# Attention part of the feed-forward block: rows reordered to position by batch, 32x32 tiles on TensorE, and the norms and turns moved between engines

### What does this kernel compute?

```python
def _ln(x, g, b, eps=1e-05):
    mu = jnp.mean(x, -1, keepdims=True)
    v = jnp.mean((x - mu) ** 2, -1, keepdims=True)
    return (x - mu) * jax.lax.rsqrt(v + eps) * g + b

def _mha(x, w, b, ow, ob):          # H = 4 heads of HD = 32
    L, N, _ = x.shape
    qkv = x @ w.T + b
    q, k, v = jnp.split(qkv, 3, axis=-1)
    rh = lambda t: t.reshape(L, N, H, HD).transpose(1, 2, 0, 3)
    q, k, v = (rh(q), rh(k), rh(v))
    scores = jnp.einsum('nhld,nhmd->nhlm', q, k) / np.float32(np.sqrt(HD))
    attn = jax.nn.softmax(scores, axis=-1)
    o = jnp.einsum('nhlm,nhmd->nhld', attn, v).transpose(2, 0, 1, 3).reshape(L, N, D)
    return o @ ow.T + ob
...
    h = _layernorm(x, axis=-1) * (1 + cb) + sb      # the block's input
    y1 = _ln(x + _mha(x, in_proj_w, in_proj_b, out_proj_w, out_proj_b), ln1_g, ln1_b)   # x here is h
    y2 = _ln(y1 + _moe(y1, wg, w1, b1, w2, b2), ln2_g, ln2_b)
```

### What was edited?

- The rows of a tile stand position by position: a position's 8 rows are neighbours, and the 128x128 mask is a row of 32x32 blocks. The loads, stores, modulation rows and routing masks follow that order.
- Scores are 32 matmuls of 32x32 tiles a pair (4 row groups x 4 heads x 2 tiles of rows) in place of 8 of 128x128; values likewise. The mask is added by VectorE.
- The probabilities, now 128x256 a pair, are turned in 32x32 blocks by one VectorE instruction in place of 8 TensorE transposes and a ScalarE copy.
- ScalarE applies mean and deviation of both norms (scale and bias); VectorE multiplies by the gain; GpSimd adds the shift, and computes two more small values a norm.
- The value projection's bias is folded ahead of the loop into the output bias, so v is a plain ScalarE copy; q is one copy in place of four.
- All rounds are written out; there is no hardware loop in this part. Logits and the turn of y1 come one round later.

```diff
-    x_t, out_t = tiles_of(x), tiles_of(out)
+    x_t, out_t = (a.rearrange("l (j n) d -> j n l d", n=SEG) for a in (x, out))
...
+            G = P // 32
...
+            score, top = sb1("fa_score", [P, NH, 2, 32]), sb1("fa_top", [P, NH, 2])
+            prob, probT = sb1("fa_prob", [P, NH, 2, 32]), sb1("fa_probT", [P, NH, 2, 32])
-            s_ps, probT_ps = ps1("fa_s_ps", [P, 2, 512]), ps1("fa_probT_ps", [P, 2, 512])
+            z, y1, y1T = sb1("fa_z", [P, 2, D]), sb1("fa_y1", [P, 2, 2, D]), sb1("fa_y1T", [P, 2, P])
+            s_ps = ps1("fa_s_ps", [P, NH, 512])
-            s_of, probT_of = (a[:, :, :].rearrange("p b (h t k) -> p (b h) t k", h=2, t=2) for a in (s_ps, probT_ps))
+            s_of = s_ps[:, :, 0:2 * 32].rearrange("p h (t k) -> p h t k", t=2)
...
+                    for k in range(4):
+                        sp.dma_start(consts[:, k, :], by_position(mods[M1_SHIFT2 + k])).then_inc(loaded, 16)
+                    for k, src in enumerate((upto, same_batch, batch_before, other_position)):
+                        sp.dma_start(by_batch[:, k, :], by_position(src)).then_inc(loaded, 16)
...
-                    pool.memset(qT[:, :, :, :], 0.0)
+                    pool.memset(none[:, :], 0.0)
                     pool.memset(v1[:, :, :, :, :], 1.0).then_inc(ready, 1)
                     pool.wait_ge(ready, 1)
                     pool.wait_ge(loaded, LOADS * 16)
+                    for k, dst in ((3, other_sb), (0, upto_sb), (1, same_sb), (2, before_sb)):
+                        pool.tensor_copy(dst[:, :].rearrange("p (n l) -> p n l", l=B),
+                                         by_batch[:, k, :].rearrange("p (l n) -> p n l", n=SEG)).then_inc(ordered, 1)
+                    pool.wait_ge(bias_steps, 4)
                     steps = Steps(pool, pool_steps)
                     def root(k, n):
                         mv_done[k].wait(pool, n + 1)
+                        normed_done[k].wait(pool, n)
+                        pool.tensor_tensor(negated[:, k, :], none[:, :], mv[:, k, :, 0], ALU.subtract)
                         steps.wait(steps.mark(pool.tensor_tensor(shifted[:, k, :], mv[:, k, :, 1], eps[:, :], ALU.add)))
...
+                        steps.wait(steps.mark(pool.tensor_tensor(rstd[:, k, :], shifted[:, k, :], power[:, :], ALU.pow)))
+                        rstd_done[k].mark(pool.tensor_tensor(offset[:, k, :], negated[:, k, :], rstd[:, k, :], ALU.mult))
+                    for n in range(-3, PAIRS + 2):
+                        if exists(n - 2):
+                            gained_done[1].wait(pool, n - 1)
+                            y1_stored.wait(pool, 16 * (n - 2))
+                            y1T_ps_done.wait(pool, n - 3)
+                            y1_done.mark(pool.tensor_tensor(y1[:, n % 2], scaled[:, 1], two(rows[:, 3, :]), ALU.add))
+                        if exists(n + 3):
+                            root(0, n + 3)
+                        if exists(n - 1):
+                            root(1, n - 1)
+                        if exists(n + 3):
+                            gained_done[0].wait(pool, n + 4)
+                            hT_ps_done.wait(pool, n + 3)
                             z_done.wait(pool, n - 1)
...
+                            h_done.mark(pool.tensor_tensor(h[:, :, :], scaled[:, 0], two(consts[:, 0, :]), ALU.add))
+                            h_biased_done.mark(pool.tensor_tensor(h_biased[:, (n + 3) % KEPT], scaled[:, 0], two(h_bias[:, :]), ALU.add))
...
                     act.wait_ge(ready, 1)
...
+                    act.wait_ge(ordered, 1)
+                    for g in range(G):
+                        last = act.copy(mask[group(g), :], other_sb[group(g), group(g)])
+                    last.then_inc(masked, 1)
+                    def normalise(k, n, src):
+                        rstd_done[k].wait(act, n + 1)
+                        for t in range(2):
+                            last = act.activation(scaled[:, k, t, :], src[:, t, :], ACT.Identity, bias=offset[:, k, t:t + 1],
+                                                  scale=rstd[:, k, t:t + 1])
+                        normed_done[k].mark(last)
+                    for n in range(-3, PAIRS + 4):
+                        if exists(n - 2):
+                            y1_done.wait(act, n - 2)
+                            normalise(1, n - 2, z)
+                        if exists(n - 1):
                             oT_ps_done.wait(act, n)
                             mha_ps_done.wait(act, n - 1)
                             oT_done.mark(act.copy(oT[:, :, :], oT_ps))
-                        if "A" in stages:
+                        if exists(n + 2):
                             hT_ps_done.wait(act, n + 3)
                             v_ps_done.wait(act, n + 2)
                             hT_done.mark(act.copy(hT[:, :, :], hT_ps))
-                        if "S" in stages:
+                        if exists(n + 1):
                             shifted_done.wait(act, n + 2)
-                            probT_ps_done.wait(act, n + 1)
+                            probT_done.wait(act, n + 1)
                             prob_done.mark(act.activation(prob[:, :, :, :], score[:, :, :, :], ACT.Exp, scale=SCALE))
-                        if "A" in stages:
+                        if exists(n + 3):
+                            h_biased_done.wait(act, n + 3)
+                            h_done.wait(act, n + 3)
+                            x_in[(n + 3) % RING].wait(act, 32 * ((n + 3) // RING) + 32)
+                            normalise(0, n + 3, xin[:, (n + 3) % RING])
+                        if exists(n - 3):
+                            y1T_ps_done.wait(act, n - 2)
+                            logit_ps_done.wait(act, n - 3)
+                            y1T_stored.wait(act, (n - 3) * 16)
+                            y1T_done.mark(act.copy(y1T[:, :, :], y1T_ps))
+                        if exists(n + 2):
                             qk_ps_done.wait(act, n + 3)
                             s_ps_done.wait(act, n + 2)
...
+                            for k, dst in enumerate((qT, kT)):
+                                last = act.activation(dst[:, :, :].rearrange("p t k -> p (t k)"), qk_ps[:, k, :], ACT.Identity,
+                                                      bias=in_b_sb[:, k:k + 1])
                             qk_done.mark(last)
...
+                            v_ps_done.wait(act, n + 3)
+                            o_ps_done.wait(act, n - 1)
+                            v_done.mark(act.copy(v1[:, (n + 2) % RING, :, :, 0:DH], v_ps.rearrange("p t (h d) -> p t h d", h=NH)))
...
+                    pe.wait_ge(bias_steps, 1)
+                    pe.matmul(r1_ps[:, 1, 0, :], bv[:, :], out_w_sb[:, :], start=True, stop=True).then_inc(bias_steps, 1)
+                    pe.wait_ge(bias_steps, 3)
                     def turn(dst, src, done):
                         for t in range(2):
                             last = pe.transpose(dst[:, t, :], src[:, t, :], ident_sb[:, :])
                         done.mark(last)
...
+                    for n in range(-3, PAIRS + 4):
+                        if exists(n + 1):
+                            qk_done.wait(pe, n + 2)
+                            shifted_done.wait(pe, n + 1)
+                            settle(pe, pe_settled)
+                            for t in range(2):
+                                for g in range(G):
+                                    for hd in range(NH):
+                                        last = pe.matmul(s_of[group(g), hd, t, :], qT[group(hd), t, group(g)], kT[group(hd), t, group(g)],
+                                                         start=True, stop=True)
+                            s_ps_done.mark(last)
+                        if exists(n - 1):
+                            o_done.wait(pe, n)
+                            hT_done.wait(pe, pairs_done(n + 2))
+                            y1T_done.wait(pe, n - 3)
+                            turn(oT_ps, o, oT_ps_done)
+                        if exists(n):
+                            probT_done.wait(pe, n + 1)
+                            v_done.wait(pe, n + 1)
+                            o_done.wait(pe, n)
+                            logit_done.wait(pe, n - 3)
+                            settle(pe, pe_settled)
                             for t in range(2):
                                 for hd in range(NH):
...
+                                    for g in range(G):
+                                        last = pe.matmul(o_ps[group(g), t, hd, :], probT[group(g), hd, t, :], v1[group(g), n % RING, t, hd, :],
+                                                         start=True, stop=True)
+                            o_ps_done.mark(last)
+                        if exists(n + 2):
                             h_done.wait(pe, n + 3)
                             hT_done.wait(pe, n + 2)
                             oT_done.wait(pe, n)
```

(123 more changed lines are left out.)

244 lines of the change are left out of this document (51 added, 193 removed).

### Where does the old version spend its time?

One profiled execution on the slowest core, in us unless ns is written; L12 is line 12 of the kernel. 1 busy time (PEld: TensorE's weight loads), 2 busy tenths in 40 slices (PEclk: granted clock), 3 DMA queues, 4 the chain that ended last, 5 costly groups with the idle time before them and its releaser, 6 DMA issues. The chain is left out here.

```text
span 3201.0 us, 91700 instructions
## 1 busy us (share of the span) xinstructions
PE 2805.9 (88%) x38066; PEld 2488.5 (78%) x38066; DVE 2353.6 (74%) x5180; ACT 1452.6 (45%) x3128; POOL 764.9 (24%) x888
## 2 busy tenths in 40 slices
PE   4777776499999999999999999999999977888875
PEld 3555554499999999999999999999999876777622
DVE  4999998567767776776777677767767735777499
ACT  2555554054444444444544444444345434555344
POOL 2444443011111211111121112111111212222276
PEclk8999998799999999999999999999999998999899
DMA  2111010200000000000000000000000002111133
GB/s 60 29 30 29 29 31 25 63 4 13 7 7 10 9 7 7 12 8 7 8 12 7 7 12 8 7 7 13 7 7 9 8 19 82 40 39 38 40 99 86
DMA packets 104373, 75.62 MB, mean 24 GB/s; under 512 B 8385, under 2 KB 101313, under 8 KB 103873
## 3 DMA queue, kind: packets, MB, share of 16 engines
q1 hardware_dynamic: 104000, 70.19, 7.7%
HBM read 48.21 MB, written 21.95 MB: 22 GB/s over the span
## 5 line engine op out<-in xcount | busy, mean ns | idle before, releaser
L1165 DVE TENSOR_TENSOR l_v<-l_ring,l_ks 64x512 f32<-64x512 f32 x1024 | 705.7, 689 | 452.3 <-PE l_ring L1027 438.6
L947 ACT ACTIVATE l_qa<-l_ring 64x512 f32<-64x512 f32 x1024 | 638.2, 623 | 619.3 <-PE l_ring L1027 610.3
L1025 PE MATMUL l_ring<-l_hT_hi,l_w_hi 128*128 128x256 f32 x3072 | 897.0, 292 | 19.1 <-DVE l_v L1165 10.4
L1027 PE MATMUL l_ring<-l_hT_hi,l_w_lo 128*128 128x256 f32 x3072 | 859.7, 280 | 0.0
L1026 PE MATMUL l_ring<-l_hT_lo,l_w_hi 128*128 128x256 f32 x3072 | 859.5, 280 | 0.0
L1025 PEld LDWEIGHTS l_ring<-l_hT_hi,l_w_hi 128*128 128x128 f32 x3072 | 578.0, 188 | 57.5 <-DVE l_qa L1179 19.7
L917 POOL TENSOR_TENSOR l_qa<-l_qa,l_rden 128x384 f32<-128x384 f32 (+1 forms) x320 | 278.9, 883 | 1327.3 <-DVE l_rden L1177 910.3
L1026 PEld LDWEIGHTS l_ring<-l_hT_lo,l_w_hi 128*128 128x128 f32 x3072 | 579.1, 189 | 0.0
L1027 PEld LDWEIGHTS l_ring<-l_hT_hi,l_w_lo 128*128 128x128 f32 x3072 | 578.9, 188 | 0.0
L1070 PE MATMUL l_o_ps<-l_qa,l_wo 64*128 64x128 f32 x8192 | 492.9, 272 | 2.4 <-DVE l_qa L1179 2.4
L1070 PEld LDWEIGHTS l_o_ps<-l_qa,l_wo 64*128 64x128 f32 x8192 | 469.0, 186 | 19.0 <-issue 2.5
(11 more groups left out here) (215 smaller groups left out, 3458.4 us busy)
## 6 DMA issues: line engine op xcount, KB each, us to landing
l_staged<-L_wqkv SPq DMA_DIRECT2D x32, 192.0 KB, 2.7
l_x<-x SPq DMA_DIRECT2D x64, 64.0 KB
x<-l_y SPq DMA_DIRECT2D x64, 64.0 KB
l_h<-x SPq DMA_DIRECT2D x64, 64.0 KB
l_xres<-x SPq DMA_DIRECT2D x64, 64.0 KB
l_wo<-L_wo SPq DMA_DIRECT2D x2, 2048.0 KB, 17.7
x<-l_xres SPq DMA_DIRECT2D x64, 64.0 KB
fa_x<-x SPq DMA_DIRECT2D x64, 64.0 KB
```

Of the source, the lines that this page charges most:

```text
L947: last = act.activation(qa[half(ab), :, heads_of(u, par), :].rearrange("p t c s -> p c t s"), ps, ACT.Relu, scale=SCALE)
L1025: pe.matmul(ps[:, c], w_hi[:, cols], hi, start=True, stop=False)
L1027: last = pe.matmul(ps[:, c], w_lo[:, cols], hi, start=False, stop=True)
L1165: last = dve.tensor_tensor(v[half(ab), :, heads_of(u, par), :].rearrange("p t c s -> p c t s"), ps, scale, ALU.mult)
```

### What were the times without the change?

| what | value |
|---|---|
| time, median of 3 | 3204.41 us (3199.44 to 3205.69) |
| time of the profiled execution | 3202.88 us |
| its span in the profile | 3201.0 us |
| busy, PE / DVE / ACT / POOL | 2805.9 / 2353.6 / 1452.6 / 764.9 us |
| mean granted TensorE clock | 0.966 of full speed |

### Faster or slower?

The kernel now needs 2.9% less time.

| | before | after |
|---|---|---|
| time, median | 3202.22 us (3199.44 to 3205.69, 4 runs) | 3108.52 us (3104.54 to 3111.22, 4 runs) |
| time of the profiled execution | 3202.88 us | 3111.22 us |
| its span in the profile | 3201.0 us | 3109.4 us |
| busy, PE / DVE / ACT / POOL | 2805.9 / 2353.6 / 1452.6 / 764.9 us | 2705.8 / 2260.7 / 1415.9 / 839.5 us |
| mean granted TensorE clock | 0.966 | 0.959 |

After over before is 0.9706, with a 95% interval of 0.9689 to 0.9723: the kernel is 94 us faster.

What follows compares the result with a forecast made beforehand. TensorE was taken to bound the round before, a chain over VectorE, GpSimd and ScalarE the round after: 9.9 to 6.8 us saves 96 us in 31 periods, setup returns about 4, giving 3112 us, between 3080 and 3145.

Steps and rivals of the forecast that it cites:

- The round falls from 9.9 to 6.8 us, and the stage by 96 us: 32 attention rounds: the period drops from 9.9 to 6.8 us, saving 3.1 us in each of 31 periods.
- TensorE bounds the round before: Round before the change: TensorE busy 8.7 us, against VectorE 7.3, ScalarE 5.2 and GpSimd 2.5.
- 64 small matmuls cost 18 ns a record, 2.3 us a round: TensorE's added score and value tiles: 128 records, several in flight as with earlier 64x64 tiles, 2.3 us.
- way to end slower: 32x32 tiles don't overlap: 128 records at 135 ns cost 17 us, period about 21, kernel 3545; slower 0.03.
- TensorE comes to 5.6 us, VectorE to 4.6 to 5.2, GpSimd to about 5: Each engine's work per round after the change, with products and passes removed and small ones added.
- A chain sets the period: Changed round: second norm's gain, VectorE to its mean (4.2 us), GpSimd's root (1.5), ScalarE's two passes (0.7), 6.4 us.
- Handoffs: Passing work between engines along the chain lifts the changed round from 6.4 to 6.8 us.
- The setup gives back about 4 us: Ahead of the rounds: mask copies and the bias chain lengthen the setup, costing about 4 us.

### Why was the prediction right?

**Main cause.** More than half of the 94 us came from taking work off TensorE in the 32 rounds of the attention part. In the kernel before with its rounds written out, TensorE's score and value products cut alone, every other engine's work kept, brought the time from 3186.0 to 3131.9 us: 54 us, with TensorE busy 5.6 us a round for 8.2. Writing out the rounds alone had saved 18 us (3186.0 us, where the kernel before measured beside it took 3204.1). The step from 3131.9 us to the changed kernel's 3108.5, 23 us, is put down to the shorter lists of the other engines: VectorE was busy 93% at 3131.9 us, and 63% in the changed kernel. This last part is a difference between two kernels that differ in more than one thing, so it is argued and not shown.

The reverse was tried too. With 20 large matmuls a round put back beside the small ones the changed kernel took 3194.4 us, and 86 of the 94 us were gone. TensorE was then busy 99%, some 9.4 us a round and more than it had before the change, so this shows that a full TensorE takes the gain away and not how large its part in the gain is.

A further part is held back in the changed kernel: TensorE stands still twelve times, mostly inside its bursts, for no reason that the profile shows. With the tile matmuls in one pass instead of two these gaps are gone and the kernel took 3083.3 us, 25 us less than the changed one and 49 less than the 3131.9.

**Step by step.**

- *The round falls from 9.9 to 6.8 us, and the stage by 96 us.* Measured 6.97 us and 90.4 us. The sum was right to 6 us, and the predicted 3112 us to 4, by some luck: the time from first scores to first reduction (7.6 us less), which the prediction left out, made up for most of the 6.
- *TensorE bounds the round before.* Half right. With the rounds written out it was busy 8.2 of 9.5 us, and the ring of waits that closes from one round to the next went through it for 6.7 us; the other 2.8 us were ScalarE's, with four q copies of 0.47 us ahead of what TensorE waited for. One copy instead of four is thus off that ring; what it alone is worth no run shows. The hardware loops, 18 us by the kernel with its rounds written out, were not in the sum as a term of their own; they were in the 9.9 us.
- *64 small matmuls cost 18 ns a record, 2.3 us a round.* Mis-sized: 64 records take 0.75 us at full clock, 12 ns each, 1.5 us a round. The prediction's way to end slower, 3545 us, was that 32x32 tiles don't overlap; they do, at 12 ns for matmuls that last 210 ns each.
- *TensorE comes to 5.6 us, VectorE to 4.6 to 5.2, GpSimd to about 5.* Measured 5.6, 4.4 and 4.6. TensorE's 5.6 us came about otherwise than in the sum. At full clock its list takes about 4.95 us, 3.2 less than the 8.2 of the written-out kernel before, where the prediction took off 3.1: the small matmuls cost 0.8 us less than predicted, and what went off was 4.7 us and not 5.4. The busy time is 5.6 us because the clock fell to 0.85 over the stage from 0.93 before.
- *A chain sets the period: the second norm's gain, VectorE's list to the second mean (4.2 us), GpSimd's root (1.5), ScalarE's two passes (0.7).* (The root is GpSimd's four small steps to one over the deviation.) This step failed in its route, not in its kind. The chain goes over the **first** norm's root: VectorE 1.83, GpSimd 1.61, ScalarE's pass and four copies 2.01, its second pass 0.93, together 6.38 us. That the predicted chain also summed to 6.4 is luck: its two ScalarE passes stood at 0.7 us, and one alone takes 0.93. The second norm's root is done 0.62 us before ScalarE takes it. What the prediction missed is that an engine goes through its list in order: ScalarE's copies between the two norms are on the chain, VectorE's work after the first mean is not. That a chain over GpSimd sets the round is shown: with the power taken out of the root (0.51 us shorter) the undisturbed round fell by 0.51 us, to 5.86, and the kernel by 12 us.
- *"Handoffs", 6.4 to 6.8 us.* The number held, the reason did not. The 13 rounds that nothing disturbs have no such loss (6.37 us). The mean is 6.97 because TensorE stands still 12 times for 0.5 to 2.4 us, ten times in the middle of a burst of small matmuls. Eleven of these gaps lie within the 31 periods, 16.4 us in all, and the periods have 18.6 us over 31 of 6.37. The two agree only roughly, as three periods at the ends are shorter than 6.37 us and work right after a gap can run at half the clock.
- *The setup gives back about 4 us.* Measured 4.2 us.

**What the gaps are.** They lie 122 to 126 matmuls apart, or a multiple of that, each matmul with a weight load: about 250 instructions, or a multiple. The distance counts instructions and not time, rounds or data. With the power taken out of GpSimd's root the gaps stand at the same matmuls as in the changed kernel, 186 us from first to last for 198. With the scores issued twice, 214 matmuls a round for 150, the distance is the same and the number of gaps 27. The kernel's own transfers are not what TensorE waits for: in three of the gaps of over 1 us the DMA engines were busy 2% of the time.

The count alone does not make a gap; the runs with gaps are those in which TensorE gets through most instructions in a us. With the tile matmuls in one pass (86 matmuls a round, 13 to 14 a us) there is none and the kernel took 3083.3 us. With 20 large matmuls added there are 190 a round, more than in the changed kernel, but only 20 a us, and there is none either. The changed kernel has 21 to 22 a us and 12 gaps, the one with the scores issued twice 25 a us and 27 gaps (3154.6 us). These are means over rounds, of four kernels, and 20 lies close to 21, so they give an order and no limit.

The Trainium skill, "Runtime: NRT & Kernel Launch", section "Instruction fetch mechanics", says that a sequencer refills its instructions in blocks of 256, fetched while the present block runs. By that rule, the trace agrees on the distance: 616 matmuls and 616 loads are 1232 instructions, and five blocks are 1280; that the waits, which the trace does not count, fill up the rest is an assumption. The same section calls the cost of crossing a block mostly hidden. In the runs without gaps the trace agrees; in the changed kernel the measurement differs, 0.5 to 2.4 us a gap. That the gap is the fetch itself no row shows, since the trace has no record of which block arrives when. That it goes by instructions is shown, and its mechanism stays open.

### What carries over to other kernels?

When matmuls are split into tiles, count TensorE's instructions as well as its time. A burst of tile matmuls here ran through them at some 12 ns a pair of matmul and weight load, and halving the tile matmuls (one pass instead of two, at lower precision) gained 25 us in a kernel whose undisturbed round TensorE did not set. When several engines come out about equally busy, look for the ring over their in-order lists, and count on it whatever stands between two links in the same list. Before putting a saving down to one engine, ask which is next: here VectorE's 7.4 us a round stood right behind TensorE's 8.2, and with TensorE's work alone cut the round stopped at 7.7 us, where the changed kernel has 6.97.

### What did the runs show that was not expected?

- Doubling 32 tile matmuls a round, 0.75 us of TensorE, cost 1.57 us a round (8.54 for 6.97). The gaps of 0.5 us or more went from 12 to 27, and the granted clock over the stage from 0.85 to 0.80. Adding 20 *large* matmuls instead, 4.65 us of TensorE a round, left no gap at all, at full clock, in rounds of 9.54 us.
- The changed stage ran at a granted clock of 0.85 and, with the tile matmuls in one pass and no gap, at 0.80; the written-out kernel before ran at full clock while TensorE was busy 86%. After a gap of 2.14 us four output matmuls took 1.06 us for 0.61. The clock did not follow TensorE's busy share alone: the written-out kernel before with TensorE's products cut had 0.94 at 73% busy, the one-pass kernel 0.80 at 80%. The lower clock cost nothing in the one-pass kernel, where the chain went past TensorE and the round stayed at 6.38 us.
- Writing out rounds of large matmuls took 18 us off the kernel, 14 of them in the 31 periods, which went from 9.65 and 10.8 us by turns to a steady 9.53. The Trainium skill, "Runtime: NRT & Kernel Launch", section "Instruction fetch mechanics", says that a taken branch to a place outside the instructions already fetched breaks their sequential fetch; the measured saving agrees in direction, and no row shows the fetch.
